# Middle iterations of a fused attention and MoE kernel: uses with 128x64 tiles placed side by side

## The chip, the cores and the metric

The kernel runs on one NeuronCore of a Trainium2 chip. The metric is the device time of one execution in microseconds (us). The median of three runs of the kernel before is 685.04 us (684.6 to 686.29).

## The reference

The input x has shape (2, 1024, 128). It is normalised per token, goes through 16 attention heads and through a mixture of 64 experts, and the two results are multiplied into it:

```python
xn = _layernorm(x, axis=-1)
# attention: 16 heads of 64; scores of row c are k[c] . q[C], causal over C
scores = einsum('bach,baCh->bacC', k, q)
attn = softmax(where(causal, scores, -1e10) / 8)
s = einsum('aeh,bach->bce', W_O, einsum('bacC,baCh->bach', attn, v))
# experts: top 3 of 64, at most 64 tokens each
h = gelu(einsum('ecd,edh->ech', buf, w1) + b1)      # hidden width 512
y = einsum('ech,ehd->ecd', h, w2) + b2
g = silu(sum over the 3 chosen of gate * y)
return x + s * g
```

## The kernel before

**Loop over head pairs.** The heads are taken in 8 pairs, one pair per iteration `p`. The program has the iterations "first", "second", five equal ones in a hardware loop ("mid", `p` = 2 to 6), "last", and a short "end". Each has 32 steps, `s` = 0 to 31, one for each item: an item is one head of the pair and one tile of 128 score rows (batch 0 in items 0 to 15, batch 1 in 16 to 31; the rows grow from 128 to 1024 columns within each batch, two items for each length).

**A step on each engine.** TensorE computes the scores of item `s` into one of two `ps_s` buffers (L618, L619, and the mask at L621), then transposes the probabilities of item `s - 2` in pieces of up to four tiles into one of two `ps_t` banks (L633), then does the *uses* that the table `MIDDLE` lists for this step. VectorE takes the row minimum of the scores (L1047), copies the first piece of a long item's transposes (L1062) and reads out its uses. ScalarE takes the exponential (L787), copies the last piece (L806) and reads out its uses. Every engine goes through the same table in the same order, and each engine's queue is strictly in that order. The scores of item `s` wait for the exponential of item `s - 2`. After items 7, 15, 23 and 31 VectorE takes reciprocals, and ScalarE widens them (L813), in the next step and ahead of its uses.

**Uses.** A use is one piece of work that ends in a `ps_m` bank. Its first index is the batch, or for experts the number `e` of one of five expert pairs in this iteration:

- `q`, `k`: projections of the next unit, three matmuls each (L575). ScalarE makes the high half (L754), VectorE then the low half (L922), and only this second read frees the bank. `v`: twelve matmuls (L579), read by ScalarE (L758).
- `rsum`: transposes of the widened reciprocals (L661), read by ScalarE. `pv`: probabilities times v (L682), in tiles of 128x64, read by VectorE (L1091). `out`: z times W_O (L690), read by VectorE (L1100).
- `tok`: transpose of an expert pair's tokens (L697), read by VectorE (L1104). `up`: first expert layer (L701), tiles of 128x64, read by VectorE into `hid` (L1108). `hidT`: four transposes of the hidden rows (L707), read by ScalarE (L848). `down`: second layer (L714), tiles of 128x64, read by VectorE into `y_sb` (L1115).

**Banks.** There are two `ps_m` banks. The uses take them in turn by their number in the list, so a use waits until the use two places ahead of it has been read out:

```python
number = {use: n for n, use in enumerate(use for s in sorted(steps) for use in steps[s])}
...
pe.wait_ge(misc_done[bank], before)      # misc_use: all earlier uses of this bank
```

**SyncE's queue.** It issues all transfers in one written order. In a middle iteration: the weights of the next heads; `load_up` for expert pair 2; `load_wo`; `stack(1)` (12 moves that place q and k of batch 1, after both `k` uses of batch 1); `load_up` for expert pairs 3 and 4, after `up 0` and `up 1` are read out; for each of the five expert pairs, after its `down`, a store of `y_sb` and four loads (`results_out`); `stack(0)` (12 moves, after both `k` uses of batch 0, for the scores of item 0 of the next iteration); and `load_up` for two pairs of the next iteration, after `up 3` and `up 4`. A `load_up` has four transfers, and `tok` waits for all four.

After the last expert results GpSimd gathers them with indirect transfers (L551), and they are summed and multiplied in.

Of the kernel before, what the change touches and what calls it, by code (L numbers as in the profile page):

```python
# [78 lines left out]
def chunk_plan():  # L79
# [9 lines left out]


MIDDLE = {
    1: [("rsum", 1, 1)], 2: [("pv", 1, 1)], 4: [("out", 1, 1), ("hidT", 0)], 5: [("q", 1, 0), ("q", 1, 1)],
    7: [("down", 0), ("hidT", 1)], 8: [("tok", 0)], 9: [("tok", 1), ("down", 1), ("hidT", 2)],
    10: [("hidT", 3)], 11: [("k", 1, 0), ("k", 1, 1)], 12: [("down", 2), ("down", 3)],
    13: [("hidT", 4), ("v", 1, 0)], 14: [("rsum", 0, 0), ("up", 0)], 15: [("pv", 0, 0)],
    16: [("out", 0, 0), ("v", 1, 1)], 17: [("rsum", 0, 1)], 19: [("tok", 2), ("up", 1)], 20: [("down", 4)],
# [3 lines left out]
}  # L100

FIRST = {
# [1062 lines left out]
```

## Time and profile before

| | |
|---|---|
| median of the runs | 685.04 us (684.6 to 686.29) |
| profiled execution | 685.96 us, span 684.1 us |
| mean granted TensorE clock | 0.982 |
| TensorE matmul busy | 630.0 us (92%) |
| TensorE weight loads | 407.2 us (60%) |
| VectorE busy | 442.8 us (65%) |
| ScalarE busy | 436.3 us (64%) |
| GpSimd busy | 100.4 us (15%) |

The span goes from the first to the last instruction of the profiled execution. A share is that of an average over the whole span. Matmuls are pipelined and the ends of their records are modelled, so the distance between two starts is a better measure of what a piece of work takes on TensorE than its length. The last 60 us of the span are mostly the gathers.

### The profile page before, as it was taken

The numbers are of one execution on the slowest core, as the hardware profiler recorded it, in microseconds if no ns is written. First come the engines' busy times: TensorE is split into PE (matmuls) and PEld (weight loads), VectorE is DVE, ScalarE is ACT, GpSimd is POOL, SyncE is SP. The second block draws the span as 40 slices with busy tenths as digits, with TensorE's granted clock in tenths as the row PEclk, the third lists the DMA queues.
The fourth block names the chain that finished last, engine by engine and source line by source line (L and its number), as shares of the span: only waits on it lengthen the run. The fifth ranks groups of instructions, "written<-read, shape, count | busy, mean of one in ns | idle before, by whom it ended". The sixth has DMA issues, their size and how long they took to land.

```text
span 684.1 us, 15188 instructions
## 1 busy us (share of the span) xinstructions
PE 630.0 (92%) x4888; PEld 407.2 (60%) x4888; DVE 442.8 (65%) x834; ACT 436.3 (64%) x1032; POOL 100.4 (15%) x113
## 2 busy tenths in 40 slices
PE   4588999799999999999999999999999999998970
PEld 1555565465666666775667656775667656675540
DVE  7689474665747575665846665675846657366773
ACT  3465655664686658775687648865587656876540
POOL 2001777300000000000000000000000000017773
PEclk9989999999999999999999999999999999999995
DMA  3605941231814576057723477056732466226122
GB/s 97 210 2 128 317 104 40 52 105 54 221 39 103 162 194 183 7 138 214 204 80 90 143 190 213 4 142 182 194 123 59 138 195 184 76 74 166 51 63 76
DMA packets 66068, 85.82 MB, mean 125 GB/s; under 512 B 10280, under 2 KB 31164, under 8 KB 66032
## 3 DMA queue, kind: packets, MB, share of 16 engines
q1 hardware_dynamic: 62960, 80.84, 42.4%
q0 software_dynamic: 3072, 4.52, 2.4%
q8 instruction: 20, 0.33, 0.2%
q14 instruction: 16, 0.13, 0.1%
HBM read 53.54 MB, written 8.39 MB: 91 GB/s over the span
## 4 chain that ended last, share of the span: by engine, by line
PE 73%; DVE 9%; POOL 6%; issue 5%; ACT 3%; DMA 1%; SPq 1%; POOLq 0%; DVEq 0%; ACTq 0%
PE ps_m L682 16%; PE ps_t L633 15%; PE ps_s L618 8%; PE ps_s L619 7%; PE ps_m L701 5%; PE ps_m L714 5%; PE ps_m L575 5%; POOL w_sb L551 4%; PE ps_m L690 3%; PE ps_m L707 3%; DVE row_min L1047 3%; PE ps_m L579 2%; POOL b_sb L551 2%; PE ps_m L661 2%; PE ps_s L621 2%
## 5 line engine op out<-in xcount | busy, mean ns | idle before, releaser
L787 ACT ACTIVATE probs<-ps_s,row_min 128x128 f32<-128x128 f32 (+7 forms) x256 | 190.2, 743 | 206.9 <-DVE row_min L1047 203.3
L1047 DVE TENSOR_REDUCE row_min<-ps_s 128x1 f32<-128x128 f32 (+7 forms) x256 | 191.0, 753 | 59.0 <-PE ps_s L621 55.6
L633 PE MATMUL ps_t<-ident,probs 128*128 128x128 f32 x1152 | 177.6, 277 | 10.6 <-DVE probsT L1062 5.9
L633 PEld LDWEIGHTS ps_t<-ident,probs 128*128 128x128 f32 x1152 | 123.7, 141 | 34.8 <-ACT probsT L806 10.2
L618 PE MATMUL ps_s<-q_hl,k_hh 128*128 128x512 f16 (+3 forms) x384 | 126.8, 330 | 13.6 <-ACT probs L787 9.7
L682 PE MATMUL ps_m<-probsT,v_sb 128*64 128x512 f32 (+3 forms) x768 | 130.9, 490 | 0.3 <-ACT probsT L806 0.3
L619 PE MATMUL ps_s<-q_hl,k_ll 128*128 128x512 f16 (+3 forms) x384 | 120.7, 328 | 0.0
L806 ACT ACTIVATE probsT<-ps_t 128x128 f32<-128x128 f32 (+3 forms) x256 | 111.1, 434 | 2.6 <-PE ps_t L633 1.8
L551 POOL DMA_INDIRECT w_sb<-results_dram,from_slot x36 | 36.5, 1014 | 495.0 <-DMA results_dram<-y_sb 484.4
L682 PEld LDWEIGHTS ps_m<-probsT,v_sb 128*64 128x64 f32 x768 | 52.7, 137 | 77.7 <-issue 68.7
L1062 DVE COPY probsT<-ps_t 128x512 f32<-128x512 f32 x128 | 87.3, 682 | 6.2 <-PE ps_t L633 6.2
L922 DVE SCALAR_TENSOR_TENSOR parts<-ps_m,parts 128x512 f16<-128x512 f32 x64 | 42.1, 687 | 57.4 <-ACT parts L754 57.4
L618 PEld LDWEIGHTS ps_s<-q_hl,k_hh 128*128 128x128 f16 x384 | 38.0, 99 | 65.3 <-issue 24.1
L1091 DVE TENSOR_TENSOR z_sb<-ps_m,rec_rows 128x512 f32<-128x512 f32 x32 | 22.0, 688 | 67.5 <-PE ps_m L682 67.4
L621 PE MATMUL ps_s<-mask,ident_b 128*128 128x128 bf16 x256 | 56.3, 220 | 0.0
L542 POOL DMA_INDIRECT slots_dram<-xn,to_slot x48 | 46.9, 977 | 61.8 <-issue 61.8
L575 PE MATMUL ps_m<-xT_hl,w_hl 128*128 128x512 f16 x192 | 52.1, 403 | 1.7 <-DVE parts L922 1.0
L787 ACT ACTIVATION_READ_ACCUMULATOR probs<-ps_s,row_min 128x1 f32 x256 | 50.9, 199 | 0.0
L619 PEld LDWEIGHTS ps_s<-q_hl,k_ll 128*128 128x128 f16 x384 | 37.9, 99 | 20.3 <-issue 0.6
L754 ACT ACTIVATE parts<-ps_m 128x512 f16<-128x512 f32 x64 | 36.2, 603 | 6.1 <-PE ps_m L575 6.0
L690 PE MATMUL ps_m<-w_o,z_sb 128*128 128x128 f32 x256 | 34.3, 278 | 2.7 <-issue 2.7
L690 PEld LDWEIGHTS ps_m<-w_o,z_sb 128*128 128x128 f32 x256 | 30.9, 191 | 7.0 <-DVE tokT L1104 4.1
(94 smaller groups left out, 585.9 us busy)
## 6 DMA issues: line engine op xcount, KB each, us to landing
w_sb<-w_in SPq DMA_DIRECT2D x32, 512.0 KB, 3.6
w_sb<-w_in SPq DMA_DIRECT2D x64, 256.0 KB
q_hl<-parts SPq DMA_DIRECT2D x64, 128.0 KB
k_hh<-parts SPq DMA_DIRECT2D x64, 128.0 KB
k_ll<-parts SPq DMA_DIRECT2D x64, 128.0 KB
b_sb<-b_in SPq DMA_DIRECT2D x64, 128.0 KB, 3.6
slots_dram<-w_sb SPq DMA_DIRECT2D x4, 512.0 KB, 4.1
b_sb<-b_in SPq DMA_DIRECT2D x64, 32.0 KB
```

The costliest lines, as they stand in the source:

```text
L551: pool.indirect_dma_start(gathered[t // GRP][:, t % GRP, k, :], None, results, bass.IndirectOffsetOnAxis(ap=from_slot[:, n:n + 1], axis=0) ...
L575: last = pe.matmul(ps_m[bank][:, :], w, x[:, at:at + W4], start=(m == 0), stop=(m == 2))
L618: pe.matmul(o, k_hh[b][:, h, rows], q_hl[b][:, h, cols], start=True, stop=False)
L619: last = pe.matmul(o, k_ll[b][:, h, rows], q_hl[b][:, h, cols], start=False, stop=not has_diagonal)
L621: last = pe.matmul(ps_s[t % 2][:, P * i:n], ident_b[:, :], mask[:, :], start=False, stop=True)
L633: last = pe.transpose(ps_t[n % 2][:, P * (j % GRP):P * (j % GRP) + P], probs[:, t % SLOTS, P * j:P * j + P], ident[:, :])
L682: last = pe.matmul(o[DH * h:DH * h + DH, off:W4], v_sb[b][:, j, DH * h:DH * h + DH], probsT[g][:, h, j, off:W4], start=(j == 0), stop=(j = ...
L690: last = pe.matmul(o[:, P * i:P * i + P], z_sb[:, g, P * i:P * i + P], w_o[:, :], start=True, stop=True)
L787: act.activation(probs[:, t % SLOTS, 0:n], ps_s[t % 2][:, 0:n], ACT.Exp, bias=row_min[:, t % 4:t % 4 + 1], scale=-1.0, accum_out=row_sum[: ...
L806: act.activation(probsT[g][:, h, GRP * g:i + 1, P * (i % GRP):P * (i % GRP) + P], ps_t[n % 2][:, 0:P * m].rearrange("p (a b) -> p a b", b= ...
L1047: dve.tensor_reduce(row_min[:, t % 4:t % 4 + 1], ps_s[t % 2][:, 0:P * (i + 1)], AX_X, ALU.min).then_inc(min_ready, 1)
L1062: dve.tensor_copy(probsT[1][:, h, 0:GRP, P * (i % GRP):P * (i % GRP) + P], ps_t[n % 2][:, :].rearrange("p (a b) -> p a b", b=P)).then_inc( ...
```

## The change

It rewrites the table `MIDDLE` of the five middle iterations and nothing else. The 44 uses stay the same; their order and the steps in which they stand change. `up`, `down` and `pv` are the uses with 128x64 tiles. `down 1` moves next to `down 0` in step 7, `up 0` and `down 4` next to `pv` in step 15, `up 1` from step 19 to step 23 between `k 0` and `pv`, `up 2` from 25 to 27, and `up 3` from 28 to 30 beside `up 4`. `hidT 1` moves from step 7 to step 5 ahead of `q`, `hidT 2` from 9 to 8 and `hidT 3` from 10 to 9. With the numbers of the uses their banks change too.

```diff
 MIDDLE = {
-    1: [("rsum", 1, 1)], 2: [("pv", 1, 1)], 4: [("out", 1, 1), ("hidT", 0)], 5: [("q", 1, 0), ("q", 1, 1)],
-    7: [("down", 0), ("hidT", 1)], 8: [("tok", 0)], 9: [("tok", 1), ("down", 1), ("hidT", 2)],
-    10: [("hidT", 3)], 11: [("k", 1, 0), ("k", 1, 1)], 12: [("down", 2), ("down", 3)],
-    13: [("hidT", 4), ("v", 1, 0)], 14: [("rsum", 0, 0), ("up", 0)], 15: [("pv", 0, 0)],
-    16: [("out", 0, 0), ("v", 1, 1)], 17: [("rsum", 0, 1)], 19: [("tok", 2), ("up", 1)], 20: [("down", 4)],
-    21: [("q", 0, 0), ("q", 0, 1)], 23: [("k", 0, 0), ("pv", 0, 1)], 25: [("tok", 3), ("up", 2), ("out", 0, 1)],
-    26: [("rsum", 1, 0), ("k", 0, 1)], 27: [("pv", 1, 0)], 28: [("up", 3)], 29: [("tok", 4), ("v", 0, 0)],
-    30: [("up", 4)], 31: [("out", 1, 0), ("v", 0, 1)],
+    1: [("rsum", 1, 1)], 2: [("pv", 1, 1)], 4: [("out", 1, 1), ("hidT", 0)], 5: [("hidT", 1), ("q", 1, 0), ("q", 1, 1)],
+    7: [("down", 0), ("down", 1)], 8: [("tok", 0), ("hidT", 2)], 9: [("tok", 1), ("hidT", 3)],
+    11: [("k", 1, 0), ("k", 1, 1)], 12: [("down", 2), ("down", 3)], 13: [("hidT", 4), ("v", 1, 0)],
+    14: [("rsum", 0, 0)], 15: [("up", 0), ("down", 4), ("pv", 0, 0)], 16: [("out", 0, 0), ("v", 1, 1)],
+    17: [("rsum", 0, 1)], 19: [("tok", 2)], 21: [("q", 0, 0), ("q", 0, 1)],
+    23: [("k", 0, 0), ("up", 1), ("pv", 0, 1)], 25: [("tok", 3), ("out", 0, 1)], 26: [("rsum", 1, 0), ("k", 0, 1)],
+    27: [("up", 2), ("pv", 1, 0)], 29: [("tok", 4), ("v", 0, 0)], 30: [("up", 3), ("up", 4)],
+    31: [("out", 1, 0), ("v", 0, 1)],
 }
```

## Rows read from the trace of the kernel before

**Rows 1.** Windows: stretch, us, then each engine's busy us, granted clock, DMA.

```profile
342.70:421.00 78.30, 78.30 (x616) 50.83 (x615) 50.16 (x85) 54.27 (x131) 0.00 (x0) 1.00 0.51 139
```

**Rows 2.** Timeline of TensorE, 367 to 387 us: start, us, instruction, tile.

```profile
367.11 1.97 PE L714 MATMUL ps_m<-w_sb,hidT 128*64 128x128 f32 x32
...
372.56 0.93 PE L633 MATMUL ps_t<-ident,probs 128*128 128x128 f32 x7
373.33 0.60 PE L661 MATMUL ps_m<-ident,rec_wide 128*128 128x128 f32 x4
373.86 1.08 PE L701 MATMUL ps_m<-w_sb,tokT 128*64 128x512 f32 x4
...
375.81 0.94 PE L633 MATMUL ps_t<-ident,probs 128*128 128x128 f32 x7
376.67 2.38 PE L682 MATMUL ps_m<-probsT,v_sb 128*64 128x512 f32 x16
...
385.80 1.09 PE L714 MATMUL ps_m<-w_sb,hidT 128*64 128x128 f32 x16
386.83 0.34 PE L618 MATMUL ps_s<-q_hl,k_hh 128*128 128x384 f16 x1
```

**Rows 3.** Timelines of TensorE and ScalarE in step 5.

```profile
352.14 1.46 PE L575 MATMUL ps_m<-xT_hl,w_hl 128*128 128x512 f16 x6
...
353.55 1.08 ACT L754 ACTIVATE parts<-ps_m 128x512 f16<-128x512 f32 x2
```

**Rows 4.** Timelines: steps 8 to 11, and ScalarE in steps 24 and 25.

```profile
356.93 0.39 PE L618 MATMUL ps_s<-q_hl,k_hh 128*128 128x512 f16 x1
...
357.74 0.82 DVE L1047 TENSOR_REDUCE row_min<-ps_s 128x1 f32<-128x640 f32 x1 [0.89 <-PE ps_s L621]
...
360.94 0.38 PE L618 MATMUL ps_s<-q_hl,k_hh 128*128 128x512 f16 x1
...
363.46 0.92 PE L633 MATMUL ps_t<-ident,probs 128*128 128x128 f32 x5
...
398.54 0.79 ACT L787 ACTIVATE probs<-ps_s,row_min 128x640 f32<-128x640 f32 x1 [4.43 <-DVE row_min L1047]
...
400.32 0.79 ACT L787 ACTIVATE probs<-ps_s,row_min 128x640 f32<-128x640 f32 x1
```

**Rows 5.** Timelines of VectorE and ScalarE in steps 14 and 15.

```profile
374.99 0.69 DVE L1108 TENSOR_TENSOR hid<-ps_m,b_sb 128x512 f32<-128x512 f32 x1 [0.41 <-PE ps_m L701]
...
375.13 0.48 ACT L806 ACTIVATE probsT<-ps_t 128x384 f32<-128x384 f32 x1
```

**Rows 6.** Timelines of TensorE, ScalarE and VectorE in step 23.

```profile
390.38 0.81 PE L575 MATMUL ps_m<-xT_hl,w_hl 128*128 128x512 f16 x3
391.12 5.81 PE L682 MATMUL ps_m<-probsT,v_sb 128*64 128x512 f32 x32
...
393.48 0.62 ACT L754 ACTIVATE parts<-ps_m 128x512 f16<-128x512 f32 x1
...
394.13 0.69 DVE L922 SCALAR_TENSOR_TENSOR parts<-ps_m,parts 128x512 f16<-128x512 f32 x1 [2.17 <-ACT parts L754]
```

**Rows 7.** Timeline of SyncE's queue, and the chain near 101 us (last row).

```profile
386.09 0.34 SPq L373 DMA_DIRECT2D tok<-slots_dram  x1
...
403.46 0.47 SPq L391 DMA_DIRECT2D b_sb<-b_in  x1
406.00 2.42 SPq L369 DMA_DIRECT2D q_hl<-parts  x4
...
411.02 2.52 SPq L369 DMA_DIRECT2D k_ll<-parts  x4
...
101.64 2.54 DMA k_ll<-parts
```

**Rows 8.** The page's DMA issues: count, KB each, median us to landing.

```profile
b_sb<-b_in SPq DMA_DIRECT2D x64, 128.0 KB, 3.6
```

**Rows 9.** Windows, a stretch of the first iteration; columns as in rows 1.

```profile
32.00:38.00 6.00, 4.23 (x14) 2.05 (x15) 4.64 (x14) 3.38 (x11) 0.00 (x0) 0.50 0.01 3
```

## The prediction, made before the changed kernel was run

> **What bounds the kernel now.** I first read the table of windows, which gives each engine's busy time in a stretch. One middle iteration takes 78.30 us and TensorE is busy in all of it at the full granted clock; VectorE has 50.16 us of work and ScalarE 54.27 [rows 1]. The five middle iterations are alike. So inside the loop every nanosecond that TensorE's order gains or loses counts, and the other two engines are a third idle on average. The average hides when they are late, so next I read the timelines of all engines through one iteration, the one that starts at 339.78 us with the scores of item 0, ends at 418.09 and gives all times below unless said otherwise. In them the reader is to see three things: what TensorE pays at the edge of a group of 128x64 tiles, when ScalarE and VectorE empty a ps_m bank, and where SyncE's queue stands.
>
> **What the change removes.** Uses that stand next to each other in one step form one group of 128x64 tiles; everything between steps (scores, transposes) is 128x128. Before, a middle iteration has 13 such groups (steps 2, 7, 9, 12, 14, 15, 19, 20, 23, 25, 27, 28, 30); after, 7 (2, 7, 12, 15, 23, 27, 30). Price of an edge: seven transposes take 0.77 us up to another 128x128 instruction (372.56 to 373.33) and 0.86 up to a 128x64 one (375.81 to 376.67), so going in costs 0.09. Going out: a `down` alone lasts 1.03 us up to the next scores (385.80 to 386.83), a second one in the same group adds 1.97 - 1.09 = 0.88, so the edge is 0.15 [rows 2]. Together 0.24 us a group; 6 groups fewer in 5 iterations give 30 x 0.24 = 7.2 us.
>
> The Trainium skill, TensorEngine Tiling (Array Packing), section Key Properties, says that changing the tiling mode drains TensorE while changing only the tile does not. The rows agree that there is a price, and it is 0.24 us for both edges. By that rule alone the change gains the 7.2 us just worked out, which is the first rival below.
>
> **What it adds: waits on banks.** Uses alternate between two ps_m banks, and a use starts only when the use two places ahead in the list has been read out. Putting uses side by side takes away the scores and transposes under which that reading was hidden. I go through the iteration with each wait.
>
> *Step 5.* `hidT 1` now goes ahead of `q 0`, `q 1`, and `q 1` needs its bank. ScalarE reaches the first copy of this step only at 353.55, behind the exponential, and a 512-column copy lasts 0.60 (two in a row 1.08), so `q 1` can start at 354.20. TensorE is there at 352.14 + 0.48 + 0.65 = 353.27 (the six matmuls of q last 1.29) [rows 3]: 0.93 us of wait. Then half of q 0.65, steps 6 and 7 1.74, two `down` 1.91: scores of item 8 start at 358.50, before at 356.93.
>
> *Step 9.* `hidT 2` (step 8) and `hidT 3` (step 9) share a bank. ScalarE empties `hidT 2` after the exponential of item 8, a copy and the widened reciprocals. The minimum starts 0.81 after the scores and lasts 0.82; the same chain undisturbed at item 24 goes 0.04 later into the exponential and needs 1.78 from there to its end (398.54 to 400.32) [rows 4]. So 358.50 + 0.81 + 0.82 + 0.04 + 1.78 = 361.95, and with the copy of 0.60 it is 362.55. TensorE is there at 361.30 and waits 1.3 us. Scores of item 10 start at 363.08 instead of 360.94: **2.14 us later**. `hidT 3` no longer stands in step 10, but this gains nothing: the transposes of item 9 wait for VectorE's copy of item 8, 2.52 us after scores 10, in both orders (363.46 before) [rows 4]. `k`, `down 2`, `down 3`, `hidT 4`, `v` are unchanged.
>
> *Step 15.* Without `up 0` in step 14 the scores of item 15 come at 373.76, but the second half of item 13's transposes needs the ps_t bank that ScalarE empties at 375.61 [rows 5]. So they end at 375.99; `up 0` starts 376.09, `down 4` at 376.95, and `pv` waits for VectorE's read of `up 0`, which starts 1.13 after it (373.86 to 374.99) [rows 2, 5] and takes 0.69: 377.95. Before, `pv` started at 376.67. **1.28 later**, 0.88 of it being `down 4`, which came in step 20.
>
> *Steps 19 to 23.* TensorE loses `up 1` and `down 4` here (1.02 + 1.03), yet the chain on the other engines stays: the weights' high half on ScalarE, their low half on VectorE, minimum 20, exponentials 20 and 21, then the two reads of q. Only the gap around `down 4` closes, and all this comes 0.30 us earlier. `k 0` therefore starts at 389.88, against 390.38 [rows 6]. Most of the time freed is idle.
>
> *Step 23, the dearest.* The list is `k 0`, `up 1`, `pv`, and `pv` needs the bank of `k 0`. ScalarE reads `k 0` at 393.48, behind exponentials 22 and 23, and VectorE from 394.13 to 394.82 [rows 6]; that depends on nothing the change speeds up but those 0.30. Before, `pv` used the other bank and started at 391.12, with this whole latency under its 5.75 us. Now it starts at 394.57. **3.45 later**; about 3 us of it is one idle gap.
>
> Sum: `pv` of step 23 starts 2.14 + 1.28 + 3.45 = 6.87 us later in the iteration, at 51.34 + 6.87 = 58.2 from its start. Everything moved ahead of it stood ahead of it before, so this is waits less groups saved.
>
> *Steps 24 to 31.* `up 2` beside `pv` and `up 3` beside `up 4` save two groups, 0.48. `pv` waits 0.15 for `k 1`; taking `up 3` out of step 28 uncovers the ps_t copies of items 26 and 27, so the stretch from `pv` to the next scores of item 0 becomes 27.4, against 26.97. For 0 to 1 us here I take 0.5.
>
> **SyncE's queue.** `up 1` finishes in step 23 instead of 19, at 58.8 (0.56 after `pv` starts). Behind its wait stand, in order, the loads of expert pair 4, five stores with five loads, the 12 moves of stack(0), and for these TensorE waits at item 0 of the next iteration. From the first load at 386.09 to the end of the last at 403.93 it takes 17.84, 0.2 ahead of it and about 0.3 for eight waits behind; 12 moves take 7.54 up to 413.54 (the last four 2.52, so the last starts 0.6 earlier), and the last lands 2.54 after its issue (first iterations) [rows 7]. 0.2 + 17.84 + 0.3 + 6.94 + 2.54 = 27.8 after `up 1`. Before, this hid: the queue was idle from 403.93 until `k` was ready at 406.00. Now the iteration takes 58.8 + 27.8 = **86.6 us**, 1.0 more than TensorE's own 58.2 + 27.4 = 85.6.
>
> The last iteration begins with `tok 5`, whose loads are issued behind stack(0): the bias lands 3.6 us after an issue [rows 8], 1.1 after TensorE gets there. With the other transfer some 1.2 us once. The tail behind it (gathers on GpSimd) only shifts.
>
> **Total.** 5 x (86.6 - 78.3) = 41.5, and 1.2: 42.7 us. The profiled execution took 685.96 (span 684.1), the median of the runs is 685.04, 0.9 less; on the median that is 727.7. I say 727.5 us. A difference under about 0.3% (2 us) can't be told from none here.
>
> **Rivals.**
> - *Only the edges count* (faster). If bank waits are hidden, 685.0 - 7.2 = 678 us. It decides if all waits of an iteration stay under 1.44 us; the wait for `k 0` alone would have to shrink from 3 us to about 1. For it: VectorE and ScalarE are busy two thirds of the time. Against: their order is fixed, and the read of `k 0` sits behind two exponentials. Chance 0.05.
> - *The gap at step 23 alone counts*, the other queues catch up elsewhere. `pv` starts when `k 0` is emptied, 4.44 after `k 0` starts, which without other waits is 50.60 - 1.1 for `up 1` - 3 x 0.24 = 48.8 into the iteration: 53.2; 53.2 + 0.6 + 27.8 = 81.6, so 5 x 3.3 + 1 = 17.5: 702.5 us. For it: each small wait hangs on chains with tenths to spare. Chance 0.15.
> - *SyncE is not late*: 5 x 7.3 = 36.5, 721 us; within the forecast's range.
> - *The clock falls* in the 3 us gap. In the sparse stretch from 32 to 38 us TensorE was granted 0.50, its 1.2 GHz level [rows 9]. Six such microseconds in each iteration cost 3 us of matmul work, less the 1.0 that the stack's lateness covers: 5 x 2 = 10 more, 738 us. Against it: in the middle iterations rows show 1.00 throughout, and the gap has dense work on one side. Chance 0.12.
> - *The change does nothing measurable*: gain and waits cancel. Chance 0.01.
>
> The forecast has 0.62, with a range of its own of 715 to 737 (1.5 us an iteration either way, for the chains added up); 0.05 is left for more than all this. The range for 8 in 10 is 702 to 740. Faster 0.05, same 0.01, slower 0.94.
>
> **What the changed profile would show.** Middle iterations of 86.6 us. The `pv` of step 23 behind an idle gap of 3 us released by VectorE's read of k (L922); `hidT 3` and `q 1` behind gaps of about 1 us released by ScalarE (L848); item 0's scores behind the last k_ll move by about 1 us; 0.24 less per joined pair. The prediction is wrong if the read of `k 0` comes clearly earlier than 4.4 us after its matmuls start, if TensorE keeps 78 us busy in an iteration of 78, or if the granted clock leaves 1.00.

## The result, and the profile after

The changed kernel takes 734.99 us (median of 6 runs, 734.61 to 735.92) against 685.15 us for the kernel before (6 runs on the same chip, 684.60 to 686.29). The ratio is 1.0727, with a 95% interval of 1.0713 to 1.0741: 7.3% slower. Its profiled execution took 735.11 us, with a span of 733.3 us, 49.2 more than before. TensorE has hardly more work and stands still more. The first line of the page, then its chain of work that ended last (each piece followed back to what released it), after and before:

```profile
PE 634.0 (86%) x4888; PEld 408.8 (56%) x4888; DVE 442.7 (60%) x834; ACT 437.4 (60%) x1032; POOL 100.3 (14%) x113
...
PE 52%; DVE 15%; issue 11%; ACT 10%; POOL 6%; SPq 3%; DMA 2%; ACTq 1%; POOLq 0%; DVEq 0%
...
PE 73%; DVE 9%; POOL 6%; issue 5%; ACT 3%; DMA 1%; SPq 1%; POOLq 0%; DVEq 0%; ACTq 0%
```

The same number of matmuls keeps TensorE busy for 634.0 us instead of 630.0, but its share of the span falls from 92% to 86%, and its share of the chain from 73% to 52%. The five middle iterations as windows, each from the scores of its item 0 to those of the next (stretch, us, busy us of each engine, granted clock, DMA); they answer to [rows 1]:

```profile
181.96:270.93 88.97, 78.91 (x617) 50.89 (x614) 50.47 (x85) 55.58 (x133) 0.00 (x0) 1.00 0.41 114
...
270.93:357.70 86.77, 78.63 (x613) 50.95 (x614) 50.03 (x84) 53.84 (x128) 0.00 (x0) 1.00 0.47 126
357.70:445.77 88.07, 80.16 (x614) 51.38 (x615) 49.75 (x84) 54.25 (x128) 0.00 (x0) 0.98 0.47 128
445.77:533.92 88.15, 80.42 (x617) 51.28 (x614) 50.17 (x85) 54.37 (x130) 0.00 (x0) 0.98 0.45 124
533.92:620.72 86.80, 78.91 (x617) 50.89 (x614) 50.45 (x85) 54.71 (x132) 0.00 (x0) 1.00 0.46 123
```

They sum to 438.76 us, 47.3 more than five times 78.30. VectorE and ScalarE have the same work as before. TensorE was busy in all of [rows 1]; now it has 78.6 to 80.4 us of work in 87 to 89. What it waits for, in the third of these iterations (357.70 to 445.77): us in total, times, longest. Before, the same view has no row from 183 to 574 us.

```profile
PE ps_m L682 <- DVE parts L922: 2.8, 1, 2.8
PE ps_m L707 <- ACT hidT L848: 1.2, 1, 1.2
PE ps_t L633 <- ACT probsT L806: 1.0, 3, 0.5
PE ps_t L633 <- DVE probsT L1062: 0.9, 3, 0.4
PE ps_s L618 <- ACT probs L787: 0.7, 2, 0.5
PE ps_m L575 <- ACT hidT L848: 0.7, 1, 0.7
PE ps_m L575 <- DVE w_hl L928: 0.4, 1, 0.4
PE ps_m L575 <- DVE parts L922: 0.4, 1, 0.4
```

Eight kinds of wait, 8.1 us together. The timeline of TensorE through the same iteration (start, us, instruction, tile, idle time before and its releaser):

```profile
372.03 0.82 PE L575 MATMUL ps_m<-xT_hl,w_hl 128*128 128x512 f16 x3 [0.73 <-ACT hidT L848]
...
374.42 1.97 PE L714 MATMUL ps_m<-w_sb,hidT 128*64 128x128 f32 x32
376.32 0.39 PE L618 MATMUL ps_s<-q_hl,k_hh 128*128 128x512 f16 x1
...
380.50 0.74 PE L707 MATMUL ps_m<-ident,hid 128*128 128x128 f32 x4 [1.22 <-ACT hidT L848]
381.08 0.38 PE L618 MATMUL ps_s<-q_hl,k_hh 128*128 128x512 f16 x1
...
396.28 1.08 PE L701 MATMUL ps_m<-w_sb,tokT 128*64 128x512 f32 x4
397.19 1.04 PE L714 MATMUL ps_m<-w_sb,hidT 128*64 128x128 f32 x16
398.15 2.37 PE L682 MATMUL ps_m<-probsT,v_sb 128*64 128x512 f32 x16
...
411.50 0.82 PE L575 MATMUL ps_m<-xT_hl,w_hl 128*128 128x512 f16 x3 [0.38 <-DVE parts L922]
412.25 1.08 PE L701 MATMUL ps_m<-w_sb,tokT 128*64 128x512 f32 x4
416.14 7.50 PE L682 MATMUL ps_m<-probsT,v_sb 128*64 128x512 f32 x32 [2.82 <-DVE parts L922]
```

The reader is to see three places. `q 1` of step 5 (372.03) and `hidT 3` of step 9 (380.50) stand behind ScalarE's copies of `hidT 1` and `hidT 2`. The group of step 15 begins with `up 0` at 396.28. In step 23, `up 1` at 412.25 is followed by nothing until `pv` at 416.14, since `pv` needs the bank of `k 0`. In [rows 6] `pv` followed `k 0` at once. The last read of that bank, on VectorE, with `up 1`'s behind it:

```profile
415.40 0.69 DVE L922 SCALAR_TENSOR_TENSOR parts<-ps_m,parts 128x512 f16<-128x512 f32 x1 [2.17 <-ACT parts L754]
416.00 0.68 DVE L1108 TENSOR_TENSOR hid<-ps_m,b_sb 128x512 f32<-128x512 f32 x1
```

The same `pv` also lasts 7.50 us instead of 5.81 here, in two of the five iterations. The granted clock around it, as windows of this stretch (columns as above):

```profile
414.00:416.00 2.00, 0.00 (x0) 0.00 (x0) 0.60 (x1) 1.36 (x4) 0.00 (x0) 1.00 0.00 0
417.00:418.00 1.00, 1.00 (x4) 0.26 (x3) 0.00 (x0) 0.00 (x0) 0.00 (x0) 0.50 0.09 26
...
420.00:421.00 1.00, 1.00 (x8) 0.39 (x6) 0.00 (x0) 0.00 (x0) 0.00 (x0) 1.00 0.84 301
```

TensorE is idle in 414 to 416, and just behind it only 4 matmuls fit in a microsecond instead of 8: the clock granted is 0.50, its 1.2 GHz level. By 420 it is back at 1.00, 2.4 GHz. Such a stretch at 0.50 is called a fall of the clock below.

SyncE's queue in the same iteration, which answers to [rows 7] (start, us, issue):

```profile
416.87 0.34 SPq L373 DMA_DIRECT2D tok<-slots_dram  x1
...
434.25 0.47 SPq L391 DMA_DIRECT2D b_sb<-b_in  x1
435.03 2.42 SPq L369 DMA_DIRECT2D q_hl<-parts  x4
...
440.06 2.52 SPq L369 DMA_DIRECT2D k_ll<-parts  x4
```

In [rows 7] it stood idle ahead of q_hl; now the loads run right into it, and item 0 of the next iteration starts at 445.77, 3.2 us after the last of its k_ll issues ends.

### The profile page after: what moved, and what is told of

The parts are those of the page before. It is cut to its first block, busy times and chain, and to the rows that moved or that the text cites. A ratio compares the mean times of both kernels' runs of the same rounds, so it can differ in the third digit from the quotient of the medians.

```text
span 733.3 us, 15193 instructions
## 1 busy us (share of the span) xinstructions
PE 634.0 (86%) x4888; PEld 408.8 (56%) x4888; DVE 442.7 (60%) x834; ACT 437.4 (60%) x1032; POOL 100.3 (14%) x113
## 4 chain that ended last, share of the span: by engine, by line
PE 52%; DVE 15%; issue 11%; ACT 10%; POOL 6%; SPq 3%; DMA 2%; ACTq 1%; POOLq 0%; DVEq 0%
PE ps_m L682 15%; PE ps_t L633 9%; DVE row_min L1047 7%; PE ps_s L618 5%; PE ps_s L619 4%; PE ps_m L714 4%; POOL w_sb L551 4%; ACT probs L787 3%; PE ps_m L701 3%; ACT probsT L806 3%; PE ps_m L575 2%; PE ps_m L690 2%; SPq L369 2%; PE ps_m L579 2%; PE ps_m L707 2%
## 5 line engine op out<-in xcount | busy, mean ns | idle before, releaser
L633 PE MATMUL ps_t<-ident,probs 128*128 128x128 f32 x1152 | 181.4, 279 | 19.4 <-DVE probsT L1062 9.5
L682 PE MATMUL ps_m<-probsT,v_sb 128*64 128x512 f32 (+3 forms) x768 | 134.0, 499 | 14.4 <-DVE parts L922 14.1
L701 PE MATMUL ps_m<-w_sb,tokT 128*64 128x512 f32 x128 | 33.4, 613 | 0.6 <-DVE parts L922 0.6
```

The lines of the kernel that those rows point to most:

```text
L633: last = pe.transpose(ps_t[n % 2][:, P * (j % GRP):P * (j % GRP) + P], probs[:, t % SLOTS, P * j:P * j + P], ident[:, :])
L682: last = pe.matmul(o[DH * h:DH * h + DH, off:W4], v_sb[b][:, j, DH * h:DH * h + DH], probsT[g][:, h, j, off:W4], start=(j == 0), stop=(j = ...
L701: last = pe.matmul(o[64 * i:64 * i + 64, :], tokT[:, e % 2, 64 * i:64 * i + 64], w1_sb[:, e % 3, i, :], start=True, stop=True)
```

## The experiments

All were compared with the kernel before on the same chip. They change the kernel after, unless "from the kernel before" is said. Each ratio is to the kernel before, with its 95% interval. The intervals of step15_back, late_steps_back, queue_order and gap_filled overlap with that of after, so their gains of 1 to 2 us are not told from none by the times alone; what is said of them rests on their traces.

| run | what it does | median us | ratio |
|---|---|---|---|
| after | the change | 734.99 | 1.0727 (1.0713 to 1.0741) |
| up1_back | `up 1` back to step 19 | 707.84 | 1.0331 (1.0314 to 1.0348) |
| hidT_back | steps 5 to 10 as before | 724.56 | 1.0573 (1.0550 to 1.0596) |
| step15_back | `up 0` back to step 14 | 732.97 | 1.0705 (1.0685 to 1.0725) |
| late_steps_back | `up 2`, `up 3` back | 733.83 | 1.0720 (1.0693 to 1.0747) |
| queue_order | SyncE's stores and loads earlier | 733.36 | 1.0703 (1.0680 to 1.0725) |
| late_steps_back_queue | both of these | 726.00 | 1.0589 (1.0547 to 1.0632) |
| k_read_first | ScalarE reads `k 0` earlier | 726.90 | 1.0614 (1.0597 to 1.0630) |
| gap_filled | spare matmuls in the gap | 733.36 | 1.0705 (1.0691 to 1.0720) |
| up1_only | before, with `up 1` moved alone | 716.25 | 1.0461 (1.0429 to 1.0493) |
| up1_only_queue_order | the same, SyncE reordered | 705.73 | 1.0297 (1.0281 to 1.0313) |
| pv_then_up2 | before, with `up 2` behind `pv` | 686.74 | 1.0029 (1.0017 to 1.0040) |

### up1_back: is step 23 the dearest?

```diff
-    17: [("rsum", 0, 1)], 19: [("tok", 2)], 21: [("q", 0, 0), ("q", 0, 1)],
-    23: [("k", 0, 0), ("up", 1), ("pv", 0, 1)], ...
+    17: [("rsum", 0, 1)], 19: [("tok", 2), ("up", 1)], 21: [("q", 0, 0), ("q", 0, 1)],
+    23: [("k", 0, 0), ("pv", 0, 1)], ...
```

> The changed kernel with `up 1` back in step 19 (step 23 holds `k 0`, `pv` again); the other moves stay. Theory (bank waits plus SyncE's queue): `pv` of step 23 no longer shares its bank order with an unread `k 0`, so the 2.8 us gap is gone, the clock stays at 1.00, and SyncE is not late. The waits of steps 5, 9 and 15 and the uncovered stretches after step 24 stay: iterations of about 82.5 us, total 685 + 5 x 4.2 = 706 us. Rival (the gap of step 23 alone counts): iterations near 78.3, total 684 to 689 us. Rival (edges only): no time would change with one move.

Measured: 707.84 us. This one use brings back 27.2 of the 49.8 us. A window of one of its iterations, from one `pv` of step 23 to the next:

```profile
320.18:402.77 82.59, 78.57 (x614) 50.92 (x613) 50.21 (x85) 54.39 (x129) 0.00 (x0) 1.00 0.48 132
```

82.59 us instead of 86.8 to 88.2. `pv` follows `k 0` without a gap and lasts 5.81 in all five. So the move of `up 1` is worth over half, but with it undone 22.7 us stay: the gap of step 23 alone is not the change.

### up1_only: the other direction, from the kernel before

```diff
-    ... 19: [("tok", 2), ("up", 1)], 20: [("down", 4)],
-    21: [("q", 0, 0), ("q", 0, 1)], 23: [("k", 0, 0), ("pv", 0, 1)], ...
+    ... 19: [("tok", 2)], 20: [("down", 4)],
+    21: [("q", 0, 0), ("q", 0, 1)], 23: [("k", 0, 0), ("up", 1), ("pv", 0, 1)], ...
```

> The kernel before with one move alone: `up 1` from step 19 to step 23 between `k 0` and `pv`. It joins one pair of 128x64 groups. Theory: `pv` behind a gap of 3 us, and `stack(0)` late because `up 1` is read out about 7 us later: iterations of 54.8 + 28.4 = 83.2 us, with the last iteration's `tok` waits a total of 709 to 713 us. Rival (`up 1` late costs only the bank wait and SyncE's queue hides): 54.8 + 27.0 = 81.8 an iteration, 703 us. Edges only: 684 us.

Measured: 716.25 us, 31 over the kernel before and 3 above what was expected. The waits of TensorE from 183 to 600 us:

```profile
PE ps_m L682 <- DVE parts L922: 14.1, 5, 2.8
PE ps_s L618 <- DMA k_ll<-parts: 4.1, 2, 2.9
PE ps_s L618 <- ACT probs L787: 2.5, 5, 0.5
```

The gap of 2.82 us is there in all five iterations. With the rest of the table as before, TensorE reaches item 0 ahead of k_ll and waits for it: one edit makes two bounds, the gap and the late queue. A third wait for k_ll, 2.33 us, stands at the head of the last iteration (601.94). The distances between the `pv` of step 23 are 85.66, 83.02, 83.45 and 83.08 us. Beside that its `pv` lasts 7.50 and 7.13 us in two iterations, the clock falls once more behind the k_ll wait of 2.93 us (0.50 from 267 to 270), and two `tok` of the last iteration wait 2.2 us.

### queue_order and up1_only_queue_order: what SyncE's order costs

Both let SyncE issue the five stores and their loads before it waits for `up 1`; the first in the kernel after, the second in that of up1_only.

```diff
                     for e in (3, 4):
+                        if kind == "mid" and e == 4:
+                            for r in range(MID_FFN):
+                                results_out(r)
                         sp.wait_ge(*up_done[e - 3])
                         load_up(first_pair + e, e)
-                if kind == "mid":
-                    for e in range(MID_FFN):
-                        results_out(e)
```

> The changed kernel, with SyncE's queue reordered in the middle iterations: the five stores and loads of the expert results stand ahead of the wait for `up 1` and load 4, not behind it. Theory: SyncE's lateness costs the waits on k_ll that the trace shows (2.35 and 0.17 us) and the two `tok` waits of the last iteration (3.2 us), less what TensorE then waits for instead: 4 to 6 us less, 729 to 731 us; iterations stay at 86.7, and at 88.1 where the clock falls, since TensorE's own path is as long as the queue's. Rival (SyncE's queue is hidden): 735 us. Rival (SyncE's queue is what sets the iteration): several us an iteration less, under 722 us.

Measured: 733.36 us, 2 above the 729 to 731 that was expected. No wait for k_ll is left in a middle iteration. But `pv` lasted 7.50 in four iterations of five, and these take 88.16 us where the one at full clock takes 86.46: a fall costs 1.7 us. So one term went and another grew, and the sum stood.

This run also settles what the scores of item 0 wait for. In the kernel after, TensorE's row names ScalarE's last exponential:

```profile
357.70 0.23 PE L618 MATMUL ps_s<-q_hl,k_hh 128*128 128x128 f16 x1 [0.24 <-ACT probs L787]
```

In queue_order the same scores start while that exponential still runs, so they don't need it:

```profile
532.04 1.11 ACT L787 ACTIVATE probs<-ps_s,row_min 128x1024 f32<-128x1024 f32 x1 [2.08 <-DVE row_min L1047]
...
532.92 0.22 PE L618 MATMUL ps_s<-q_hl,k_hh 128*128 128x128 f16 x1
```

What is left for the 0.24 us is k_ll, which by the estimate further down lands at 357.8. So SyncE's path is what ends last in an iteration of after at full clock.

```diff
     # the table of up1_only, and in SyncE's loop:
                     for e in (3, 4):
+                        if kind == "mid" and e == 4:
+                            for r in range(MID_FFN):
+                                results_out(r)
...
-                if kind == "mid":
-                    for e in range(MID_FFN):
-                        results_out(e)
```

> The kernel with `up 1` alone moved to step 23, and SyncE's queue reordered as in the run of that name (expert results ahead of the wait for `up 1`). Theory: the waits on k_ll (8.5 us) and on the `tok` loads (2.2) go, 716 - 8 = 706 to 708 us if the clock falls as often; each further fall costs 1.7, so up to 712. Rival (a late SyncE costs nothing here): 716 us.

Measured: 705.73 us, 10.5 less than up1_only, although the clock fell in three of its iterations. From `pv` to `pv` the two without a fall at their head take 81.75 and 81.76 us; the first as a window:

```profile
320.93:402.68 81.75, 78.43 (x613) 50.72 (x613) 50.00 (x85) 54.16 (x129) 0.00 (x0) 1.00 0.50 135
```

81.75 is 3.45 more than 78.30: as much as the prediction worked out for the gap of step 23, now by itself. Against the 83.0 to 83.5 of up1_only, the late queue is worth 1.3 us or more in each iteration when TensorE has no other wait.

### hidT_back: steps 5 and 9

```diff
-    ... 5: [("hidT", 1), ("q", 1, 0), ("q", 1, 1)],
-    7: [("down", 0), ("down", 1)], 8: [("tok", 0), ("hidT", 2)], 9: [("tok", 1), ("hidT", 3)],
+    ... 5: [("q", 1, 0), ("q", 1, 1)],
+    7: [("down", 0), ("hidT", 1)], 8: [("tok", 0)], 9: [("tok", 1), ("down", 1), ("hidT", 2)],
+    10: [("hidT", 3)],
```

> The changed kernel with steps 5 to 10 as before: `hidT 1`, `hidT 2`, `hidT 3` and `down 1` back in their places, so `down 0` and `down 1` are two groups again. Theory: the waits of steps 5 and 9 go, 2.14 us less in each iteration on TensorE and on SyncE's path: 735 - 10.7 = 724 us, the gap of step 23 and its clock unchanged. Rival (the gap of step 23 alone counts, small waits are absorbed later): 735 us. Edges only: 1.2 us more.

Measured: 724.56 us, 10.4 less than after: 2.1 us an iteration, on the theory's number and 10 us away from the rival's, although the clock fell in four of its iterations and in two of after's. Its waits from 183 to 610 us (its line numbers are one higher) have no row with hidT left:

```profile
PE ps_m L683 <- DVE parts L923: 14.1, 5, 2.8
PE ps_t L634 <- ACT probsT L807: 4.9, 15, 0.5
PE ps_s L619 <- DMA k_ll<-parts: 2.8, 1, 2.8
```

SyncE's path was as long as TensorE's, and still this wait of the first third comes off the total: both paths start at step 23, and what comes ahead of it delays both.

### k_read_first: what sets the gap

ScalarE takes its read of `k 0` in step 23 ahead of exponential 23 instead of behind it.

```diff
                 for s in range(ITEMS):
+                    early = steps[s][:1] if kind == "mid" and s == 23 else []
+                    for use in early:
+                        consume(use)
...
-                    for use in steps.get(s, ()):
+                    for use in steps.get(s, ())[len(early):]:
```

> The changed kernel; in step 23 of the middle iterations ScalarE reads `k 0` ahead of exponential 23 and its copy, not behind them. TensorE's and VectorE's order are unchanged. Theory: the read comes 1.05 us earlier, so `pv` and the end of `up 1` do too, on both paths that bound the iteration: 5.2 us less, and with a gap of 1.8 us instead of 2.8 the clock stays at 1.00, which gives back some 2.5 more: 727 to 730 us. Rival (the clock fell for another reason): 730 us with the same falls. Rival (the gap has another cause than ScalarE's order): 735 us.

Measured: 726.90 us. The gap is 1.77 us in all five iterations, as in this row of TensorE's timeline (its `pv` records run over 5.81 us in each of the five):

```profile
327.94 5.81 PE L682 MATMUL ps_m<-probsT,v_sb 128*64 128x512 f32 x32 [1.77 <-DVE parts L925]
```

1.05 us less of gap is 5.3 of the 8.1 us gained; no fall follows this gap, and the two falls of after had cost 1.3 us each. So the place of ScalarE's read in its fixed order makes 1.05 us of the gap, and not a lack of time on that engine, whose work is unchanged. The 1.77 us that are left lie behind exponential 22, which still stands ahead of the read.

The clock did fall once in this run, at another place: at the head of the second iteration, behind a shorter idle time than 2.82 us.

A row of TensorE's timeline, then a window:

```profile
269.29 0.23 PE L618 MATMUL ps_s<-q_hl,k_hh 128*128 128x128 f16 x1 [2.16 <-DMA k_ll<-parts]
...
270.00:273.00 3.00, 3.00 (x17) 2.94 (x17) 1.62 (x4) 1.92 (x6) 0.00 (x0) 0.50 0.96 296
```

From there to the scores of item 16 it takes 46.73 us instead of the 45.55 of the first iteration, so this fall cost 1.2.

### gap_filled: is the long `pv` a matter of the clock?

`up 1` is computed three times, so that useless matmuls fill part of the gap.

```diff
-                        for i in range(2):
+                        for i in range(2) if (kind, own) != ("mid", 1) else (0, 1, 0, 1, 0, 1):
```

> The changed kernel; in the middle iterations `up 1` is computed three times over into the same bank with the same values, 1.8 us of useless matmuls in the gap ahead of `pv`. Theory: `pv` still starts when `k 0` is read, so this work costs nothing, and the clock no longer falls: 2 to 4 us less than the changed kernel, 731 to 733 us, all five `pv` of step 23 at 5.8 us. Rival (the falls have nothing to do with the gap): 735 us and `pv` of 7.5 us in some iterations. Rival (the extra work delays `pv`): more than 735.

Measured: 733.36 us, 1.6 less than after. TensorE's timeline:

```profile
415.33 2.79 PE L701 MATMUL ps_m<-w_sb,tokT 128*64 128x512 f32 x12
419.23 5.81 PE L682 MATMUL ps_m<-probsT,v_sb 128*64 128x512 f32 x32 [1.10 <-DVE parts L922]
```

The idle time is 1.10 us and `pv` takes 5.81 in all five iterations. TensorE's idleness made the slow `pv`, not its operands or the order of tiles. The gain is small, since SyncE's path stays: a fall lengthens an iteration of after only from 86.8 to 88.1. Two falls less would give 2.7 us; the first two iterations, 89.89 and 87.99 us from scores to scores (the first with a wait of 3.3 for k_ll), gave 2.1 of that back; in the second of them the clock fell at its head, behind the wait of 3.3, which cost 1.2. The clock is a term of some 3 us, not of 49.

### step15_back: `up 0` in its old step

```diff
-    14: [("rsum", 0, 0)], 15: [("up", 0), ("down", 4), ("pv", 0, 0)], ...
+    14: [("rsum", 0, 0), ("up", 0)], 15: [("down", 4), ("pv", 0, 0)], ...
```

> The changed kernel with `up 0` back in step 14, so step 15 holds `down 4`, `pv`. One group more (0.24 us), but item 13's transposes no longer stand waiting and `pv` does not wait for `up 0`: 0.4 us an iteration less, 733 us. Rival (edges only): 736 us. Rival (no difference): 735 us.

Measured: 732.97 us, 2.0 less than after, and the clock fell in four of its iterations. The trace shows the part more plainly than the time: `pv` of step 23 starts 57.98 to 58.07 us into the five iterations, in after 58.44 to 58.54, so 0.46 earlier. The prediction has 0.4 for it, 1.28 less 0.88. An `up 0` that only saved an edge would have made it start later. `down 4` had to be paid here in any case, and the time that it and `up 1` freed is mostly idle: from `pv` of step 15 to `k 0` it takes 13.35 us (398.15 to 411.50) instead of 13.71, for 2.05 us less work.

### late_steps_back and late_steps_back_queue: the last quarter

```diff
-    ... 25: [("tok", 3), ("out", 0, 1)], 26: [("rsum", 1, 0), ("k", 0, 1)],
-    27: [("up", 2), ("pv", 1, 0)], 29: [("tok", 4), ("v", 0, 0)], 30: [("up", 3), ("up", 4)],
+    ... 25: [("tok", 3), ("up", 2), ("out", 0, 1)], 26: [("rsum", 1, 0), ("k", 0, 1)],
+    27: [("pv", 1, 0)], 28: [("up", 3)], 29: [("tok", 4), ("v", 0, 0)], 30: [("up", 4)],
```

> The changed kernel with `up 2` back in step 25 and `up 3` in step 28; everything up to step 24 is as changed. TensorE's path from `pv` of step 23 to the next scores is 28.2 us in the changed kernel and 26.97 in the one before. Theory: undoing gives TensorE 1.2 us an iteration, but SyncE's path (28.4 us behind the same `pv`) is as long and stays, so it is worth nothing where the clock stays up: only the falls (1.7 us each) are partly covered. 732 to 735 us, with waits on k_ll of 1 to 1.5 us in each iteration. Rival (TensorE alone sets the iteration): 735 - 6 = 729 us or less.

Measured: 733.83 us, 1.2 less than after. The clock fell in all five iterations; four take 86.9 to 87.2 us and the first 88.64, with a wait of 1.3 for k_ll. The others have no such wait: with a fall they last as long as TensorE's own path, which is 1 us shorter than the 88.1 of after with a fall. At full clock after is at 86.8 already, which is SyncE's path; by that this kernel couldn't be faster at full clock, but no such iteration is in its trace.

```diff
     # the table of late_steps_back, and in SyncE's loop:
                     for e in (3, 4):
+                        if kind == "mid" and e == 4:
+                            for r in range(MID_FFN):
+                                results_out(r)
...
-                if kind == "mid":
-                    for e in range(MID_FFN):
-                        results_out(e)
```

> As the run before (`up 2` in step 25, `up 3` in step 28), with SyncE's queue reordered as well (expert results ahead of the wait for `up 1`). Theory: with the queue out of the way TensorE gets the 1.2 us of each iteration: 733.4 - 6 = 727 us, up to 729 if the clock falls in all five. Rival (SyncE's path was not as long as TensorE's): no difference from the run before.

Measured: 726.00 us (722.92 to 729.23), 7.8 less again. Its iterations take 85.50 at full clock and up to 87.17 with a fall. queue_order took 86.46 at full clock: the moves of `up 2` and `up 3` cost TensorE 0.96 us an iteration. Neither edit alone gave more than 1.6 us, both give 9.0. Part of the 9.0 is the clock, which differs from run to run: two runs took 722.92 and 723.55 us at a mean granted clock of 0.980 and 0.978, the other two 728.46 and 729.23 at 0.967 and 0.969. The run of after with the lowest clock, 0.970, took 735.08, so at a like clock both edits give about 6 us. That rest is what the theory said: TensorE's path of 86.46 and SyncE's of 86.8 were nearly as long as each other, and either hides what the other saves.

### pv_then_up2: a pair that should pay, from the kernel before

`up 2` goes from step 25 behind the `pv` of step 27. It joins two groups and puts no new wait on a bank.

```diff
-    ... 25: [("tok", 3), ("up", 2), ("out", 0, 1)],
-    26: [("rsum", 1, 0), ("k", 0, 1)], 27: [("pv", 1, 0)], ...
+    ... 25: [("tok", 3), ("out", 0, 1)],
+    26: [("rsum", 1, 0), ("k", 0, 1)], 27: [("pv", 1, 0), ("up", 2)], ...
```

> The kernel before with one move: `up 2` from step 25 to step 27, behind `pv` and not ahead of it. It joins one pair of groups, and no use shares a bank with one unread: `pv` has the bank that `rsum` left, `up 2` that of `k 1`, read during `pv`. Theory: 0.24 us an iteration less, 684.0 us, ratio about 0.998, if no copy of ps_t is uncovered. Rival (uncovered copies eat it): 685.1 us or up to 2 us more.

Measured: 686.74 us, ratio 1.0029 (1.0017 to 1.0040), where 684.0 was expected. The rival, that uncovered copies eat the gain, was right. TensorE's timeline in steps 26 and 27:

```profile
401.09 0.33 PE L633 MATMUL ps_t<-ident,probs 128*128 128x128 f32 x1 [0.46 <-ACT probsT L806]
...
403.69 2.37 PE L682 MATMUL ps_m<-probsT,v_sb 128*64 128x512 f32 x16
405.89 1.03 PE L701 MATMUL ps_m<-w_sb,tokT 128*64 128x512 f32 x4
406.86 0.39 PE L618 MATMUL ps_s<-q_hl,k_hh 128*128 128x512 f16 x1
```

The edge between `pv` and `up 2` is gone, but step 25 has lost the 1 us under which ScalarE copied the transposes, and 0.46 us of wait stands in step 26. An iteration takes 78.62 us instead of 78.30: 0.24 saved and some 0.56 lost.

No kernel here beats the one before.

## Why the prediction was right, and where it missed

The direction, the mechanism and the range held, and the median of 735.0 lies inside 715 to 737; it is 7.5 us over the 727.5 and nearer to the 738 of the rival in which the clock falls. That range is also wider than its own reason: 1.5 us an iteration either way are 7.5 us, which gives 720 to 735, and the median is at the very end of that. By its own steps:

- **Edges.** Two `down` in one group last 1.90 us (374.42 to 376.32), as priced from [rows 2]; in step 15 `up` and `down` take 0.91 and 0.96, where 0.86 and, with the wait for the read of `up 0`, 1.00 were forecast. The Trainium skill, TensorEngine Tiling (Array Packing), section Key Properties, says that changing the tiling mode drains TensorE; the trace agrees that an edge costs something, and 0.24 us a group is too little to pay for one wait.
- **Steps 5 and 9.** Waits of 0.73 and 1.22 us where 0.93 and 1.3 were forecast. The scores of item 10 start 23.38 us after those of item 0, before 21.16: 2.22 later, forecast 2.14. hidT_back shows 10.4 us for it.
- **Step 15.** `pv` starts 40.45 into the iteration instead of 36.89: 3.56 later in all, forecast 3.42. step15_back shows the avoidable part.
- **Steps 19 to 23.** `k 0` starts 0.36 us earlier than before, counted from `pv` of step 15; forecast 0.30. The prediction's 389.88 for it doesn't follow from that (390.38 less 0.30 is 390.08), and only its "about 3 us" of idle time hangs on it.
- **Step 23.** The `pv` starts 58.44 to 58.54 us into each of the five iterations, forecast 58.2, behind 2.82 us of idle time, forecast 3. The matmuls of `k 0` started at 411.50 and VectorE had read `k 0` by 416.09, 4.59 us later, forecast 4.44. up1_only_queue_order shows the 3.45.
- **Steps 24 to 31.** From `pv` to the next scores of item 0 TensorE by itself takes 27.9 at full clock (504.98 to 532.92 in queue_order), forecast 27.4, and 28.3 in the kernel after (329.38 to 357.70), where SyncE's path ends last. This term was too small, and of the bounds of 0 to 1 us the upper one held: the moves cost 0.96. Taking `up 2` out of step 25 was priced as an edge saved with the cover lost only at step 28. But of the six ps_t waits in the list of the result three stand behind that `pv` (0.47 us at 428.45, in step 26, then 0.31 and 0.15), late_steps_back has none of these three, and pv_then_up2 has the first: the use taken out of step 25 uncovers a copy too.
- **SyncE.** 27.8 us behind `up 1` were forecast; in the iteration from 270.93 k_ll's four issues end at 355.83, so by 0.6 and 2.54 it lands at 357.8, and the next scores start at 357.70. That gives the iterations at full clock, 86.77 and 86.80, against 86.6. That these come out right rests on SyncE's path alone: TensorE's own was forecast at 85.6 and takes 86.46 in queue_order, so of the 1.0 us between the two paths 0.3 is left, and the lateness of SyncE by itself is worth less for this change than the step from 85.6 to 86.6 says.

What makes 49.2 us of the forecast 42.7 in the profiled execution:

- 2.4 in the first middle iteration (88.97 for 86.6): TensorE waits 2.35 us for k_ll at 270.93. Two of SyncE's issues last longer there than in the next iterations:

```profile
253.42 1.42 SPq L503 DMA_DIRECT2D results_dram<-y_sb  x1
...
265.67 3.40 SPq L369 DMA_DIRECT2D k_ll<-parts  x4
```

- 3.0 in the two iterations with a fall (88.07 and 88.15 for 86.6), of which 2.6 is the clock and the rest what the other two iterations have as well. The prediction had the fall of the clock as a rival at 0.12, against it that the middle iterations show 1.00 throughout and that dense work stands ahead of the gap. The rival was right that the gap is enough, and too dear: 1.7 us a fall (7.50 less 5.81) and not 3, of which 1.3 is left in the iteration where 2 were forecast, and not in every iteration. It should have had more weight, and a part of it in the sum.
- 0.4 in the other two iterations, 86.77 and 86.80 for 86.6.
- 2.0 behind the loop: two `tok` of the last iteration wait 1.50 and 1.73 us for b_sb, where one wait of 1.2 was forecast.
- 1.25 less ahead of the loop: the first middle iteration starts at 181.96 instead of 183.21. Across the traces of these kernels, whose code up to there is the same, it starts at 181.6 to 184.8; this is the spread of single executions.

**The rivals.** That only the edges count fell with the first list of waits. That the gap of step 23 alone counts fell with hidT_back and up1_back, which left 22.7 us. That SyncE is not late (721) fell with up1_only_queue_order, 10.5 us; late_steps_back_queue agrees, with some of its 7.8 us due to the clock. The 721 itself could not have come out even with SyncE on time, since TensorE's own path was 0.9 us longer than it assumed (five iterations of 86.46 give about 726). Of the three signs named for a wrong prediction, the read of `k 0` did not come earlier and TensorE did not stay busy in an iteration of 78; the third, that the clock leaves 1.00, did occur.

What stays open: why the clock falls behind the same gap in some iterations and not in others (it also fell behind waits for k_ll of 2.16, 2.93 and 3.29 us, and not behind others of 2.35 and 2.78), and why single issues of SyncE last longer in the first middle iteration.

## What to carry to other kernels

Before uses that share two banks in turn are put side by side, work out for each when the bank two places back is read out, and which copy the work taken away from a step was hiding. Where two paths start from one wait, as TensorE's and SyncE's did here, undo them together before one of them is called harmless. A removed overhead of 0.24 us pays only if no wait longer than that takes its place.

## What the runs showed of the hardware that was not expected

- **An idle gap in dense work can halve the clock.** Behind 2.82 us of idle time TensorE went to 0.50 and `pv` took 7.50 us (7.1 to 8.7 in some) instead of 5.81; this happened in 27 of 40 such iterations over eight kernels. Behind the gaps of 1.77 us and 1.10 us in step 23 it happened in none of five each, and in the middle iterations of the three kernels without a gap in none. Elsewhere it happened behind a wait of 2.16 us in k_read_first and not behind one of 2.78 us in hidT_back, so the length of the gap alone does not decide. The Trainium skill, TensorE: Matmul & The Clock Gate, Part 1, gives 1.2 GHz as the level of an idle engine; the windows above agree, with 4 matmuls in a microsecond at 0.50 and 8 at 1.00.
- **Issues of SyncE are not all equally long.** In the first middle iteration one store's issue took 1.42 us where others take 0.42, and four k_ll moves 3.40 instead of 2.52. A queue with slack hides that; here it came out as 2.35 us on TensorE.
